# Cross-attention over all tokens: scores from the stacked rows, their maxima as rows of the stack, another order of the first stage, packed loads

## The chip, the cores and the metric

The kernel runs on all 8 cores of one Trainium2 chip. Cores 0 to 3 work on batch element 0, cores 4 to 7 on element 1; the cores exchange nothing. The metric is the device time of the slowest core, in microseconds (us). Before the change the median of three runs is 193.91 us (193.61 to 193.97).

## The reference, cut to what matters

```python
# layer 0, all 1024 tokens of a batch element; 64 context tokens; D = 256, 16 heads of 16
xq  = ada_ln(x,   cond, Wss_q,  bss_q)      # (1+scale) * layernorm + bias, scale and bias = silu(cond) @ W + b
xkv = ada_ln(ctx, cond, Wss_kv, bss_kv)
q = xq @ Wq + bq ; k, v = split(xkv @ Wkv + bkv)
x1 = x + softmax(q k^T / 4) v @ Wp + bp     # cross-attention
# layer 1: ada_ln(cond @ aff1_w + aff1_b), self-attention over the 1024 tokens, then
# cross-attention to ctx, ada_ln 2, a GELU feed-forward 256 -> 1024 -> 256
```

## The kernel before, in words

A core keeps 1024 tokens of one batch element, its own 256 first. Layer 0 and the keys and values of layer 1 are computed for all 1024 tokens, in two chunks `c` of 512; everything later for the 256 own tokens. Each engine has its own program, a fixed list in written order with waits on semaphores; nothing is planned or reordered at run time. The change lies in the first stage, up to about 70 us, which all later work waits for.

Loads: SyncE (SP) issues them in one list (lines 265 to 299), then the moves of the query stack. `ctx`, `vec` and `consts` are three loads, `x` comes in packets of 1 KB.

Start: the modulation vectors (`modulation_rows(k)` and `modulation_turn(k)` on TensorE, `take_modulation(k)` on ScalarE, `modulation(k)` on VectorE, line 1017) need a weight slice `w_ada`. k = 0 and 1 serve this stage, k = 2 serves the layer norm of layer 1. `chunk_spreads`, `chunk_centre` (line 951) and `turn_rows` (line 475) make the normalised, transposed x of a chunk; `project` (line 481) makes Q. `high` on ScalarE and `low_parts` on VectorE (line 983) split Q into a rounded part and the rest, since the products of fp32r operands are made of three terms (`PRODUCTS`: high by high, low by high, high by low).

Scores: `scores(c, i)` (line 493) multiplies 128 tokens with `kbd`, the keys spread block-diagonally over 512 columns per half of the heads, in three products for each half: six matmuls of 512 columns. `maximum(c, i)` (line 991) reduces their 1024 columns on VectorE, `turn_maxima` (line 500) transposes the four results, `take_maxima` (line 1276) copies them to SBUF as `maxT`.

Weights: `weights(c, p)`, eight per chunk, computes the transposed scores of a pair of heads once more: one matmul over a stack of 96 rows (`ka`, queries, three copies of 32 rows; `kst`, keys, line 510), and a second one (`pick` by `maxT`, line 514) that subtracts the maximum. The stack `ka` is filled by 12 DMAs per chunk from `qkT` (`stack`, issued by SP, line 288). `exponentials` (line 1281) follow, then `sum_weights` (line 522), `attend` (line 530), `divide` (a reciprocal, line 997), `spread_recips` (line 539), `take_out`, `normalise` (line 1004) and `project_out` (line 549), `add_out` and the statistics of the next layer norm. The order of these calls on TensorE is written out by hand in lines 594 to 660; weights of one chunk stand between scores of the other.

## Time and profile before

| | |
|---|---|
| profiled execution | 193.35 us, span of its slowest core 191.6 us |
| median of the runs | 193.91 us |
| TensorE busy / VectorE / ScalarE | 93% / 60% / 50% of the span |
| first weight slice landed, core 0 | 12.36 us |
| scores of chunk 0 begin, core 0 | 27.8 us |
| first reciprocal / second reciprocal | 51.70 / 65.18 us |

The profile is of one execution. The time of an execution is its slowest core's; 1.75 us of it lie outside the span. A matmul's own duration covers its whole way through the array; back to back they follow each other at a shorter distance, which the chain of waits shows (a length divided by its count). A multiplication of float32 operands is recorded as two matmuls.

### The profile page before, as it was taken

Reading aid. Unit: us, or ns where it says so; the run is one execution under the profiler, and the core shown is the slowest. Engines: PE = TensorE matmul, PEld = TensorE weight load, DVE = VectorE, ACT = ScalarE, POOL = GpSimd, SP = SyncE. Lnnn points to the kernel's source line nnn. Section 1 sums busy time; section 2 is a strip of 40 time slices with the busy share of each in tenths; the row PEclk is TensorE's granted clock in tenths of the full one; section 3 lists DMA queues with packets and bytes.
Section 4 is the critical chain, followed back from the end, with each engine's and each line's share of the span. In section 5 each row is a group of like instructions: output and inputs, shape, how many; then the busy total and the mean of one; then the engine's idle time right before and its main releaser. Section 6 shows DMA issues by size and latency. Waiting matters only on the chain.

```text
span 191.6 us, 3114 instructions; the slowest of 8 cores (187.8 to 191.6 us)
## 1 busy us (share of the span) xinstructions
PE 177.9 (93%) x1187; PEld 114.6 (60%) x1187; DVE 114.3 (60%) x263; ACT 96.1 (50%) x192; POOL 41.3 (22%) x53
## 2 busy tenths in 40 slices
PE   6639879999899999989989999999999999999994
PEld 2225448577587597656846454545444478857994
DVE  2243797544423847989899877878610126295591
ACT  3203369252353431743584899666779623441730
POOL 2120096900000201049822000000300092005000
DMA  3999947898000000151835940000000000000001
GB/s 43 193 310 308 277 146 180 214 311 213 21 0 3 0 2 0 31 137 38 204 86 110 338 160 0 0 4 0 0 4 0 2 5 0 0 0 3 0 0 55
DMA packets 7646, 16.28 MB, mean 85 GB/s; under 512 B 1392, under 2 KB 3024, under 8 KB 7120
## 3 DMA queue, kind: packets, MB, share of 16 engines
q1 hardware_dynamic: 7344, 13.99, 27.5%
q0 software_dynamic: 288, 2.10, 3.5%
q8 instruction: 9, 0.15, 0.4%
q14 instruction: 5, 0.04, 0.1%
HBM read 9.48 MB, written 0.26 MB: 51 GB/s over the span
## 4 chain that ended last, share of the span: by engine, by line
PE 81%; DVE 8%; DMA 5%; issue 2%; ACT 1%; SPq 1%; DVEq 0%
PE ps L712 11%; PE ps L722 9%; PE ps L698 8%; PE ps L481 6%; PE ps L493 6%; DMA w_ada<-in_w_ada 5%; PE ps L920 4%; PE ps L558 4%; PE ps L549 4%; PE ps L566 4%; PE ps L930 3%; PE ps L475 2%; PE ps L539 2%; PE ps L522 2%; DVE w_q L1212 2%; PE ps L510 2%
## 5 line engine op out<-in xcount | busy, mean ns | idle before, releaser
L1140 DVE TENSOR_REDUCE negmax_half<-ps 128x1 f32<-128x512 f32 x64 | 40.6, 683 | 7.7 <-PE ps L698 7.5
L1414 ACT ACTIVATE probs<-ps 128x512 f32<-128x512 f32 x64 | 34.6, 598 | 13.1 <-PE ps L712 12.4
L698 PE MATMUL ps<-ka,qm 96*128 96x512 f32 x64 | 22.8, 424 | 0.8 <-issue 0.8
L712 PE MATMUL ps<-qm,ka 97*128 97x512 f32 x64 | 23.3, 445 | 0.0
L722 PE MATMUL ps<-probs,w_ada 128*32 128x256 f32 x256 | 20.0, 390 | 0.0
L327 POOL TENSOR_TENSOR rstd<-spread,minus_half 128x4 f32<-128x4 f32 (+1 forms) x6 | 5.2, 867 | 58.3 <-DVE spread L973 43.4
L712 PEld LDWEIGHTS ps<-qm,ka 97*128 97x128 f32 x64 | 9.8, 188 | 12.5 <-ACT probs L1414 11.1
L698 PEld LDWEIGHTS ps<-ka,qm 96*128 96x128 f32 x64 | 12.0, 189 | 6.4 <-DVE negmax_half L1140 2.6
L1281 ACT ACTIVATE probs<-ps 128x512 f32<-128x512 f32 x16 | 8.5, 599 | 13.2 <-PE ps L514 13.2
L991 DVE TENSOR_REDUCE negmax<-ps 128x16 f32<-128x1024 f32 x8 | 9.7, 1224 | 6.4 <-PE ps L493 6.1
L493 PE MATMUL ps<-kbd,qkT 128*128 128x512 f32 x48 | 12.1, 397 | 1.4 <-DVE qkT L983 1.4
L566 PE MATMUL ps<-ka,pick 96*128 96x512 f32 x37 | 12.6, 420 | 0.0
L1271 ACT ACTIVATE qkT<-ps,vec 128x512 fp32r<-128x512 f32 x8 | 5.5, 687 | 13.1 <-PE ps L481 13.1
L493 PEld LDWEIGHTS ps<-kbd,qkT 128*128 128x128 f32 x48 | 8.7, 188 | 4.4 <-issue 2.7
L722 PEld LDWEIGHTS ps<-probs,w_ada 128*32 128x32 f32 x256 | 5.1, 108 | 10.3 <-issue 7.1
L1314 ACT ACTIVATE qm<-qoT,consts 32x512 fp32r<-32x512 f32 x16 | 10.9, 712 | 0.2
L1159 DVE RECIPROCAL rec_g<-ps 128x8 f32<-128x8 f32 x4 | 0.8, 205 | 14.9 <-PE ps L731 14.9
L1265 ACT ACTIVATE xT<-ps,ada_b,ada_a 128x512 f32<-128x512 f32 x8 | 5.9, 771 | 6.6 <-PE ps L475 6.6
L573 PE MATMUL ps<-xT 128*128 128x512 f32 x8 | 7.8, 1101 | 1.4 <-DVE xT L1049 1.4
L429 POOL CAST qkT<-xh 128x2048 fp32r<-128x2048 f32 x1 | 1.9, 1891 | 32.3 <-PE ps L698 32.3
L341 POOL TENSOR_TENSOR x_tok<-x_tok,bc 128x512 f32<-128x512 f32 (+1 forms) x5 | 8.5, 1703 | 0.5 <-DVE w_kv L1234 0.5
L558 PE MATMUL ps<-w_sa,xT 128*128 128x256 f32 x32 | 8.2, 382 | 0.0
(168 smaller groups left out, 319.4 us busy)
## 6 DMA issues: line engine op xcount, KB each, us to landing
ka<-qkT SPq DMA_DIRECT2D x48, 128.0 KB, 2.4
w_ada<-in_w_ada SPq DMA_DIRECT2D x4, 512.0 KB, 9.8
x_tok<-in_x SPq DMA_DIRECT2D x2, 512.0 KB, 9.0
w_sa<-in_w_sa SPq DMA_DIRECT2D x1, 1024.0 KB, 16.2
w_ca<-in_w_ca SPq DMA_DIRECT2D x1, 1024.0 KB, 7.1
xT<-in_w POOLq DMA_DIRECT2D x1, 1024.0 KB, 7.8
xh<-in_w POOLq DMA_DIRECT2D x1, 1024.0 KB, 11.1
bc<-in_bc SPq DMA_DIRECT2D x1, 768.0 KB, 15.2
```

What stands on the lines that cost most here:

```text
L341: nc.gpsimd.tensor_tensor(rows, rows, bc[:, BROAD.index(name)].unsqueeze(1).to_broadcast([P, n, D]), ALU.add).then_inc(done, 1)
L481: last = nc.tensor.matmul(bank(c, 2 + o), w[:, d, o * P:(o + 1) * P], xT[:, d, c * CH:(c + 1) * CH], start=(d == 0), stop=(d == DB - 1))
L493: last = nc.tensor.matmul(bank(c, i % 2 * 2 + d), qkT[:, l, d, at:at + P], kbd[:, 0, r, d, :], start=(k == 0), stop=(k == len(PRODUCTS) - 1))
L558: last = nc.tensor.matmul(ps[:, SA_VALUE_BANKS[c][i // 2], i % 2 * D:(i % 2 + 1) * D], xT[:, d, at:at + P], w_sa[:, 2, d, :], start=(d == ...
L566: nc.tensor.matmul(ps[:, k, :], pick[0:MAX_ROW, 0, :], ka[0:MAX_ROW, 0, 0:CH], start=True, stop=True)
L698: nc.tensor.matmul(job_bank(("scores", u)), qm[0:MAX_ROW, g, hp, s, i * P:(i + 1) * P], ka[0:MAX_ROW, 2 * g + s, h * CH:(h + 1) * CH], sta ...
L712: nc.tensor.matmul(ps[:, T_BANKS[u % len(T_BANKS)], :].rearrange("p (e n) -> p e n", e=2), ka[0:MAX_ROW + 1, 2 * g + s, kb * P:(kb + 1) * ...
L722: last = nc.tensor.matmul(ps[32 * j:32 * j + 32, PV_BANKS[g % 2], 0:OWN], v_grp[:, kb, g * HG + j, :], sa_probs[:, step % 4, j, :], start= ...
L991: nc.vector.tensor_reduce(negmax[:, c, i, :], ps[:, k:k + 2, :].rearrange("p d (h k) -> p (d h) k", k=LK), AX.X, ALU.max, negate=True).the ...
L1140: nc.vector.tensor_reduce(negmax_half[:, h, g, n:n + 1], job_bank(("scores", u)), AX.X, ALU.max, negate=True).then_inc(sa_job_taken, 1)
L1314: move = nc.scalar.activation(qm[r * PAIR:(r + 1) * PAIR, g, hp], qoT[at, MET[r]].bitcast(F32), ACT.Copy, scale=even_mask[at, hp:hp + 1])
L1414: nc.scalar.activation(to, ps[:, T_BANKS[u % len(T_BANKS)], :], ACT.Exp, scale=SCALE).then_inc(sa_exp_done, 1)
```

## The change

`scores` takes its operands from the stack: eight matmuls of 96 rows by 128 columns for 128 tokens in place of six of 512 columns, each with its own query weights. So the keys' stack `kst` is made from the keys directly (`stack_keys` on VectorE, one DMA for the middle third), `kbd` of layer 0 is gone, and the scores wait for the moves into `ka`. The moves are issued by ScalarE (4 of a chunk's 12) and SP (8). The transposed maxima are moved by a DMA from ScalarE's queue into rows 96 and 97 of `ka`, where `kst` has matching rows, so that `weights` is one matmul of 98 rows and `pick` by `maxT` is left out here. Both Q projections of a chunk follow each other. `modulation(2)` and the matmuls that feed it move from ahead of the scores to behind the first chunk's reciprocals. The small loads are packed into one, `ctx` goes to ScalarE's queue, `x` and `w_ada` are laid out contiguously, and some loads go behind the query stack's moves.

```diff
-        SS_BANK = {ADA_KV: 4, ADA_Q: 3, ADA_1: 4, ADA_2: 1}
+        SS_BANK = {ADA_KV: 4, ADA_Q: 3, ADA_1: 0, ADA_2: 1}
...
+        def queries_to_stack(queue, c, g, r):
+            tokens = slice(c * CH, (c + 1) * CH)
+            queue.dma_start(ka[r * PAIR:(r + 1) * PAIR, g * DB:(g + 1) * DB, tokens].bitcast(F32),
+                            qkT[g * PAIR:(g + 1) * PAIR, MOVED[r], :, tokens].bitcast(F32)).then_inc(ka_in[c][g], 16)
...
-            sp.dma_start(ctx_tok[0:LK, :], t["ctx"]).then_inc(ctx_in, 16)
-            sp.dma_start(vec[:], t["vec"]).then_inc(vec_in, 16)
-            sp.dma_start(consts[:], t["consts"]).then_inc(const_in, 16)
-            x_dram = t["x"].rearrange("(n p) d -> p n d", p=P)
-            sp.dma_start(x_tok[:, 0:QB], x_dram[:, 0:QB]).then_inc(x_in[0], 16)
-            sp.dma_start(w_ada[:, ADA_Q], t["w_ada"][:, ADA_Q]).then_inc(ada_in[ADA_Q], 16)
+            sp.dma_start(small[:], t["small"]).then_inc(const_in, 16)
+            sp.dma_start(x_tok[:, 0:QB], t["x"][0]).then_inc(x_in[0], 16)
+            sp.dma_start(w_ada[:, ADA_Q], t["w_ada"][ADA_Q]).then_inc(ada_in[ADA_Q], 16)
             sp.dma_start(w_q0[:], t["w_q0"]).then_inc(wq_in, 16)
-            sp.dma_start(w_ada[:, ADA_KV], t["w_ada"][:, ADA_KV]).then_inc(ada_in[ADA_KV], 16)
+            sp.dma_start(w_ada[:, ADA_KV], t["w_ada"][ADA_KV]).then_inc(ada_in[ADA_KV], 16)
+            sp.dma_start(x_tok[:, QB:TB], t["x"][1]).then_inc(x_in[1], 16)
             sp.dma_start(w_kv0[:], t["w_kv0"]).then_inc(kv0_in, 16)
             sp.dma_start(bc[:, 0, :], t["bc"][0:D].partition_broadcast(P)).then_inc(bv_in, 16)
-            sp.dma_start(x_tok[:, QB:TB], x_dram[:, QB:TB]).then_inc(x_in[1], 16)
-            sp.dma_start(w_ada[:, ADA_1], t["w_ada"][:, ADA_1]).then_inc(ada_in[ADA_1], 16)
+            sp.dma_start(w_p0[:], t["w_p0"]).then_inc(wp_in, 16)
...
+            def stack_queries(c):
+
+                for r, ready in ((2, q_high), (1, q_low)):
+                    for g in range(NG):
+                        sp.wait_ge(ready[c], DB)
+                        queries_to_stack(sp, c, g, r)
+
+            stack_queries(0)
+            sp.wait_ge(kst_made, 1)
+            sp.dma_start(kst[PAIR:2 * PAIR].bitcast(F32), kst[0:PAIR].bitcast(F32)).then_inc(kst_copied, 16)
+            stack_queries(1)
+            sp.dma_start(w_ada[:, ADA_1], t["w_ada"][ADA_1]).then_inc(ada_in[ADA_1], 16)
+            sp.dma_start(w_sa[:], t["w_sa"]).then_inc(own_in, 16)
+            sp.dma_start(w_ada[:, ADA_2], t["w_ada"][ADA_2]).then_inc(ada_in[ADA_2], 16)
+            sp.dma_start(w_ca[:], t["w_ca"]).then_inc(own_in, 16)
             sp.wait_ge(fills_made, FILL_ROWS)
+            for c in range(NC):
+                sp.wait_ge(st_full[c], NP)
             sp.dma_start(ka[MAX_ROW:MAX_ROW + 1].bitcast(F32).rearrange("r a (q n) -> r (a q) n", n=NP * L // P),
                          ones[:]).then_inc(ones_in, 16)
-            sp.dma_start(w_p0[:], t["w_p0"]).then_inc(wp_in, 16)
-            sp.dma_start(w_sa[:], t["w_sa"]).then_inc(own_in, 16)
-            stack(0, range(NG), q_high, q_low)
-            sp.dma_start(w_ada[:, ADA_2], t["w_ada"][:, ADA_2]).then_inc(ada_in[ADA_2], 16)
-            sp.dma_start(w_ca[:], t["w_ca"]).then_inc(own_in, 16)
-            stack(1, range(NG), q_high, q_low)
...
+            chunk_root(1, 1)
             low_context(0)
-            pool.wait_ge(ktx_step, 3)
-            spread_heads(0, 1, ktx_low[:, 0], kbd_low)
-            chunk_root(1, 1)
...
             def scores(c, i):
-                pe.wait_ge(q_high[c], DB)
-                pe.wait_ge(q_low[c], DB)
                 if i >= 2:
                     pe.wait_ge(max_done[c], i - 1)
                 at = c * CH + i * P
-                for d in range(DB):
-                    for k, (l, r) in enumerate(PRODUCTS):
-                        last = nc.tensor.matmul(bank(c, i % 2 * 2 + d), qkT[:, l, d, at:at + P], kbd[:, 0, r, d, :],
-                                                start=(k == 0), stop=(k == len(PRODUCTS) - 1))
+                for slot in range(NP):
+                    if i == 0 and slot % DB == 0:
+                        pe.wait_ge(ka_in[c][slot // DB], 16 * len(MOVED))
+                    last = nc.tensor.matmul(bank(c, i % 2 * 2 + slot // PB)[:, slot % PB * P:(slot % PB + 1) * P],
+                                            ka[0:MAX_ROW, slot, at:at + P], kst[0:MAX_ROW, slot, :], start=True, stop=True)
                 last.then_inc(s_full[c], 1)
...
-                pe.wait_ge(ka_in[c][k], 16 * len(MOVED))
-                nc.tensor.matmul(ps[:, WEIGHT_BANKS[c][p], :], kst[0:MAX_ROW, slot, :],
-                                 ka[0:MAX_ROW, slot, c * CH:(c + 1) * CH], start=True, stop=False)
                 if p == 0:
-                    pe.wait_ge(maxT_ready[c], 1)
-                nc.tensor.matmul(ps[:, WEIGHT_BANKS[c][p], :], pick[:, p, :], maxT[:, c, :], start=False,
+                    pe.wait_ge(max_in[c], 16)
+                nc.tensor.matmul(ps[:, WEIGHT_BANKS[c][p], :], kst[0:MAX_ROW + 2, slot, :],
+                                 ka[0:MAX_ROW + 2, slot, c * CH:(c + 1) * CH], start=True,
                                  stop=True).then_inc(st_full[c], 1)
...
             project(w_q0, 0, 0, q_full[0])
+            project(w_q0, 0, 1, q_full[0])
             pe.wait_ge(kv0_in, 16)
             pe.wait_ge(ctxT_ready, 1)
             context_keys(0)
-            project(w_q0, 0, 1, q_full[0])
-            modulation_rows(2)
             context_values(0)
-            modulation_turn(2)
-            pe.wait_ge(kbd_high, 1)
-            pe.wait_ge(kbd_low, 1)
-            for i in range(2):
-                scores(0, i)
-            pe.wait_ge(ada_ready, 3)
-            pe.wait_ge(ktx_step, 1)
-            pe.wait_ge(vtx_step, 1)
+            pe.wait_ge(ada_ready, 2)
             pe.wait_ge(xh_ready[1], 1)
             turn_rows(1)
-            for i in range(2, QB):
-                scores(0, i)
+            pe.wait_ge(ktx_step, 1)
             pe.wait_ge(xT_ready[1], DB)
             project(w_q0, 1, 0, q_full[1])
+            pe.wait_ge(vtx_step, 1)
+            project(w_q0, 1, 1, q_full[1])
+            pe.wait_ge(kst_made, 2)
+            pe.wait_ge(kst_copied, 16)
+            pe.wait_ge(kst_rows, 1)
+            for i in range(QB):
+                scores(0, i)
             turn_maxima(0)
-            project(w_q0, 1, 1, q_full[1])
-
-
-            pe.wait_ge(pick_ready, 1)
-            pe.wait_ge(kst_ready, 1)
-
+            for i in range(2):
+                scores(1, i)
             for p in range(PB):
                 weights(0, p)
-            for i in range(2):
-                scores(1, i)
+            scores(1, 2)
             pe.wait_ge(vbd_ready, 1)
             pe.wait_ge(fills_made, FILL_SUMS)
             sum_weights(0, 0)
             attend(0, 0)
-            scores(1, 2)
             for p in range(PB, PB + 2):
...
             spread_recips(0)
+            pe.wait_ge(out_taken[0], DB)
+            modulation_rows(2)
             for p in range(3):
                 weights(1, p)
+            modulation_turn(2)
             pe.wait_ge(wp_in, 16)
             project_out(0, 0)
...
             def maximum(c, i):
                 dve.wait_ge(s_full[c], i + 1)
                 k = 4 * c + i % 2 * 2
-                nc.vector.tensor_reduce(negmax[:, c, i, :],
-                                        ps[:, k:k + 2, :].rearrange("p d (h k) -> p (d h) k", k=LK),
+                nc.vector.tensor_reduce(negmax[:, c, i, :].rearrange("p (e s) -> p s e", e=2),
+                                        ps[:, k:k + 2, :].rearrange("p b (s e k) -> p (b s) e k", e=2, k=LK),
                                         AX.X, ALU.max, negate=True).then_inc(max_done[c], 1)
...
+            def stack_keys(r, src):
+
+                for k in range(PB):
+                    at = slice(k * PAIR, (k + 1) * PAIR)
                     last = nc.vector.tensor_tensor(
-                        kbd[:, 0, 0, o, :].rearrange("p (h k) -> p h k", k=LK),
-                        ktx_high[:, 0, o, :].bitcast(F32).unsqueeze(1).to_broadcast([P, HB, LK]),
-                        head_mask.unsqueeze(2).to_broadcast([P, HB, LK]), ALU.mult)
-                last.then_inc(kbd_high, 1)
+                        kst[r * PAIR:(r + 1) * PAIR, k * DB:(k + 1) * DB, :].rearrange("p d (e n) -> p d e n", e=2),
+                        src[at].unsqueeze(2).to_broadcast([PAIR, DB, 2, LK]),
+                        even_mask[at].unsqueeze(1).unsqueeze(3).to_broadcast([PAIR, DB, 2, LK]), ALU.mult)
+                last.then_inc(kst_made, 1)
...
             chunk_spreads(0, 0)
+            chunk_centre(0, 0)
             modulation(0)
-            chunk_centre(0, 0)
             modulation(1)
...
-            dve.wait_ge(const_in, 16)
-            context_keys()
             for o in range(DB):
                 low_parts(0, o, "L0_xcond_bq", q_high[0], q_low[0])
+            chunk_centre(1, 0)
             context_values(0)
-            modulation(2)
-            chunk_centre(1, 0)
-            for i in range(QB):
-                maximum(0, i)
+            dve.wait_ge(ktx_step, 2)
+            stack_keys(0, ktx_high[:, 0].bitcast(F32))
+            dve.wait_ge(ktx_step, 3)
+            stack_keys(2, ktx_low[:, 0])
             for o in range(DB):
                 low_parts(1, o, "L0_xcond_bq", q_high[1], q_low[1])
             for i in range(QB):
+                maximum(0, i)
+            for i in range(QB):
                 maximum(1, i)
             divide(0)
+            modulation(2)
             normalise(0)
...
             def take_maxima(c):
                 act.wait_ge(maxT_full[c], 1)
                 nc.scalar.activation(maxT[0:H, c, :], bank(c, 2)[0:H], ACT.Copy).then_inc(maxT_ready[c], 1)
+                act.wait_ge(maxT_ready[c], 1)
+                act.dma_start(ka[MAX_ROW:MAX_ROW + 2, :, c * CH:(c + 1) * CH].bitcast(F32),
+                              maxT[0:H, c, :].bitcast(F32)).then_inc(max_in[c], 16)
...
-            act.wait_ge(vec_in, 16)
+            act.dma_start(ctx_tok[0:LK, :], t["ctx"]).then_inc(ctx_in, 16)
+            act.wait_ge(const_in, 16)
             nc.scalar.activation(silu[:, 0], vec[:, 0:DB], ACT.Exp, scale=-1.0).then_inc(silu_step, 1)
 
-            act.wait_ge(const_in, 16)
             nc.scalar.activation(pick[:].rearrange("p n (e k) -> p n e k", e=2),
                                  ident[:, 0:H].rearrange("p (n e) -> p n e", e=2).unsqueeze(3).to_broadcast(
-                                     [P, NP, 2, LK]), ACT.Copy).then_inc(pick_ready, 1)
+                                     [P, NP, 2, LK]), ACT.Copy)
+            nc.scalar.activation(kst[MAX_ROW:MAX_ROW + 2].rearrange("r s (e n) -> r s e n", e=2),
+                                 ident[MAX_ROW:MAX_ROW + 2, MAX_ROW:MAX_ROW + 2].unsqueeze(1).unsqueeze(3).to_broadcast(
+                                     [2, NP, 2, LK]), ACT.Copy).then_inc(kst_rows, 1)
             take_modulation(0)
             act.wait_ge(ada_ready, 1)
             modulated(0, ADA_Q, 0)
             take_modulation(1)
-            high(0, 0, "L0_xcond_bq", q_full[0], q_high[0])
+            def stack_high(c):
+                act.wait_ge(q_high[c], DB)
+                for g in range(NG):
+                    queries_to_stack(act, c, g, 0)
+
+            for o in range(DB):
+                high(0, o, "L0_xcond_bq", q_full[0], q_high[0])
+            stack_high(0)
             context_keys(0)
-            high(0, 1, "L0_xcond_bq", q_full[0], q_high[0])
-            take_modulation(2)
-
-            for l, ready in enumerate((kbd_high, kbd_low)):
-                act.wait_ge(ready, 1)
-                for r in range(len(MET)):
-                    if MET[r] == l:
-                        for k in range(PB):
-                            last = nc.scalar.activation(kst[r * PAIR:(r + 1) * PAIR, k * DB:(k + 1) * DB, :],
-                                                        kbd[k * PAIR:(k + 1) * PAIR, 0, l, :, k * P:(k + 1) * P], ACT.Copy)
-            last.then_inc(kst_ready, 1)
+            modulated(1, ADA_Q, 0)
             act.wait_ge(vtx_step, 1)
             for e in range(2):
                 last = nc.scalar.activation(vbd[:, 0, :, e * DH:(e + 1) * DH],
                                             vtx[:].rearrange("p (n e k) -> p n e k", e=2, k=DH)[:, :, e, :],
                                             ACT.Copy, scale=half_mask[:, e:e + 1])
             last.then_inc(vbd_ready, 1)
-            modulated(1, ADA_Q, 0)
-            high(1, 0, "L0_xcond_bq", q_full[1], q_high[1])
+            for o in range(DB):
+                high(1, o, "L0_xcond_bq", q_full[1], q_high[1])
+            stack_high(1)
             act.wait_ge(fills_made, FILL_PADS)
             take_maxima(0)
-            high(1, 1, "L0_xcond_bq", q_full[1], q_high[1])
             exponentials(0, 0, NP)
             take_out(0, 0)
             take_out(0, 1)
+            take_modulation(2)
             take_maxima(1)
...
+        x = np.concatenate([a["x"][b, s * OWN:], a["x"][b, :s * OWN]])
+        own["x"] = x.reshape(NC, QB, P, D).transpose(0, 2, 1, 3)
         own["ctx"] = a["ctx_1024"][b]
-        own["vec"] = np.concatenate([(a[n][b] if n == "cond_1024" else a[n]).reshape(-1, P) for n, _ in VECS]).T
+        vec = np.concatenate([(a[n][b] if n == "cond_1024" else a[n]).reshape(-1, P) for n, _ in VECS]).T
+        own["small"] = np.concatenate([shape_constants(), vec], 1)
```

## Rows read from the trace of the kernel before

**Rows 1.** The profile page, chain that ended last: shares of the span.

```profile
PE 81%; DVE 8%; DMA 5%; issue 2%; ACT 1%; SPq 1%; DVEq 0%
```

**Rows 2.** All cores: us from first to last instruction, mean granted clock.

```profile
core 0: 191.6 us, clock 1.000
...
core 4: 187.8 us, clock 0.982
```

**Rows 3.** Chain of waits, core 0, 10 to 90 us: start, length, what.

```profile
2.95 9.41 DMA w_ada<-in_w_ada
...
16.29 1.97 PE ps L475 x8
...
20.07 1.72 PE ps L481 x4
...
31.68 2.75 PE ps L493 x12
...
51.70 0.97 DVE w_kv L997
...
52.80 2.02 PE ps L539 x16
...
55.06 0.23 PE ps L514
...
56.22 1.73 PE ps L549 x8
...
65.18 0.97 DVE w_kv L997
...
81.24 0.84 PE ps L461 x8
```

**Rows 4.** Timeline, core 0: start, length, engine, line, work, idle before it.

```profile
14.27 1.91 PE L573 MATMUL ps<-xT 128*128 128x512 f32 x2
...
14.86 1.38 DVE L951 TENSOR_SCALAR xh<-x_tok,mv,rstd 128x256 f32<-128x256 f32 x4
...
27.93 0.15 DVE L1017 TENSOR_TENSOR ss<-ps,vec 128x4 f32<-128x4 f32 x1
...
39.06 7.97 SPq L288 DMA_DIRECT2D ka<-qkT  x12
...
99.57 0.77 SPq L313 DMA_DIRECT2D qm<-maxT_g  x1
...
102.06 0.78 POOL L424 DMA_DIRECT2D xT<-in_w  x1 [4.66 <-DMA qm<-maxT_g]
```

**Rows 5.** By window, core 0: busy of PE, PEld, DVE, ACT, POOL; PEclk, DMA share, GB/s.

```profile
7.00:8.00 1.00, 1.00 (x2) 0.50 (x2) 0.00 (x0) 0.00 (x0) 0.00 (x0) 1.00 1.22 180
...
12.00:13.00 1.00, 0.51 (x12) 0.54 (x16) 0.05 (x1) 0.00 (x0) 0.80 (x1) 1.00 1.11 401
```

**Rows 6.** The same columns, core 4, 5 to 10 us.

```profile
5.00:10.00 5.00, 2.66 (x23) 1.30 (x22) 2.51 (x10) 1.05 (x1) 0.81 (x3) 0.84 1.06 284
```

**Rows 7.** Groups by line and form, core 0, 20 to 70 us.

```profile
L493 PE MATMUL ps<-kbd,qkT 128*128 128x512 f32 x48 | 12.1, 397 | 1.4 <-DVE qkT L983 1.4
L991 DVE TENSOR_REDUCE negmax<-ps 128x16 f32<-128x1024 f32 x8 | 9.7, 1224 | 6.4 <-PE ps L493 6.1
L1281 ACT ACTIVATE probs<-ps 128x512 f32<-128x512 f32 x16 | 8.5, 599 | 13.2 <-PE ps L514 13.2
...
L1004 DVE TENSOR_TENSOR outT<-outT,ps 128x512 f32<-128x512 f32 x4 | 2.8, 688 | 1.9 <-PE ps L539 1.8
...
L1276 ACT ACTIVATE maxT<-ps 16x512 fp32r<-16x512 f32 x2 | 1.1, 569 | 0.0
```

**Rows 8.** The columns of rows 5, core 7, 8 to 21 us.

```profile
8.00:9.00 1.00, 0.00 (x0) 0.00 (x0) 0.19 (x1) 0.00 (x0) 0.00 (x0) 1.00 0.85 136
9.00:10.00 1.00, 0.00 (x0) 0.00 (x0) 1.00 (x4) 0.00 (x0) 0.00 (x0) 0.51 0.88 168
...
20.00:21.00 1.00, 1.00 (x3) 0.19 (x1) 1.00 (x5) 0.00 (x0) 0.00 (x0) 1.00 1.01 287
```

More of the change, by code:

```diff
@@ L76, in sems @@
             return [sem(f"{name}_{k}") for k in range(n)]
-        consts = sb("consts", [NCONST])
+        small = sb("small", [NCONST + NVEC])
+        consts, vec = small[:, 0:NCONST], small[:, NCONST:NCONST + NVEC]
         ident = consts[:, C_IDENT:C_IDENT + P]
@@ L415, in bias_values @@
                     rows = v_grp[:, c * QB + i, :, 0:DH]
-                    nc.gpsimd.tensor_tensor(rows, rows, bias, ALU.add).then_inc(v_ready[c], 1)
+                    nc.gpsimd.tensor_tensor(rows, rows, bias, ALU.add).then_inc(v_ready, 1)
             bias_values(0)
@@ L565, in keep_clock @@
                 for _ in range(n):
-                    nc.tensor.matmul(ps[:, k, :], pick[0:MAX_ROW, 0, :], ka[0:MAX_ROW, 0, 0:CH], start=True, stop=True)
+                    nc.tensor.matmul(ps[:, k, :], kst[0:MAX_ROW, 0, :], ka[0:MAX_ROW, 0, 0:CH], start=True, stop=True)
             pe.wait_ge(blank_made, 1)
@@ L800, in _ @@
                     if step == LAG:
-                        for c in range(NC):
-                            pe.wait_ge(v_ready[c], QB)
+                        pe.wait_ge(v_ready, TB)
                     if step >= LAG:
@@ L851, in _ @@
                         last = nc.tensor.matmul(ps[:, 4 + 2 * i + d, :], qoT[:, l, d, i * P:(i + 1) * P],
[L852 removed]
+                                                kbd[:, r, d, :], start=(k == 0), stop=(k == len(PRODUCTS) - 1))
                     last.then_inc(cs_full, 1)
```

46 lines of the change are left out of this document (20 added, 26 removed).

## Prediction

> **What bounds the kernel now.** I read the page's chain first: TensorE holds 81% of it, DMA only 5% [rows 1]. Then the cores: they differ by 3.8 us, core 0 being the slowest, core 4 the fastest [rows 2]. The chain of core 0 says where it starts: with the first `w_ada` slice, landed at 2.95 + 9.41 = 12.36 us [rows 3]; on core 4 the bytes came at 284 GB/s between 5 and 10 us [rows 6], on core 0 at 180 in the shown microsecond [rows 5]. Behind it the chain is nearly unbroken TensorE work of the first stage to the second reciprocal at 65.18 [rows 3]. After that stage nothing is changed that has a time, so what the second reciprocal gains or loses, the end gains or loses. I therefore cut the stage in four at events that both kernels have: slice landed (12.36), first reciprocal (51.70), first `project_out` (56.22), second reciprocal (65.18), which gives 12.36, 39.34, 4.52 and 8.96 us [rows 3].
>
> **TensorE alone.** A scores matmul follows the last one at 2.75/12 = 0.229 us [rows 3]; 48 of them [rows 7] make 11.0. A `pick` matmul costs 0.23 [rows 3], 16 make 3.7. The new scores are 8 x 8 = 64 matmuls of 128 columns, a form that the trace does not have. Below: a matmul with 128 weight columns and only 64 moving ones still takes 0.84/8 = 0.105 [rows 3], and 128 columns may go under that only if these operands load faster, say half of it, 0.05. Above: two records of a full-precision matmul of 128 by 128 at 2.02/16 = 0.126 each [rows 3], 0.25. I take 0.105, the nearest in that its weights, not its columns, set it: 6.7 us. TensorE loses 11.0 + 3.7 - 6.7 = 8.0 us of work. The question is how much of that is left once the new waits are in.
>
> One page bears on the price. The Trainium skill, TensorE: Matmul & The Clock Gate, section Back-to-back issue gap, has about 81 ns for a load and matmul of 128 columns; by that the 64 would be 5.2 us, an estimate from that page. The sum would not move, as the maxima (below) set the pace at either price; no run here shows it yet.
>
> **First cut, to the slice.** One packed load replaces two ahead of `x`, and `ctx` goes to the other queue, so `w_ada` is issued at about 1.75 in place of 2.95, -1.2. `x` in 4 KB instead of 1 KB packets: with it in flight the DMA engines were as busy (share 1.22) at 180 GB/s as at 401 GB/s later (1.11) [rows 5], so something is gained there too; I give it 0.6. Bounds: -0.5 (only issue, partly lost in the queue) and -4 (core 0 gets core 4's rate, whose 284 GB/s [rows 6] bring the 1.2 MB up to this slice and what overtakes it that much earlier). Taken: -1.8. That `chunk_centre(0)` goes ahead of `modulation(0)` gives nothing: its 1.38 us (14.86 to 16.24) lie beside the warm-up matmul, 14.27 to 16.18 [rows 4], which stands ahead of the transposes at 16.29 [rows 3] in both kernels.
>
> **Second cut, slice to first reciprocal, counted from the slice.** Transposes start at 3.8 as before, the first Q projection ends at 20.07 + 1.72 - 12.36 = 9.4 [rows 3], the second, now directly behind and as long, at 11.1. `high` to 11.8. Now ScalarE issues four moves: at 0.66 each on SP (7.97/12 [rows 4]) 2.4 to 2.6 us; behind them stand `context_keys` (to 15.1), the scaled transposes of chunk 1 (16.7) and with them both projections of chunk 1, to 20.1. The bound for such an issue on ScalarE is from 0.1 up to the 0.77 of the SP's row [rows 4]; for four, a gain of 2 or a loss of 0.5. Beside it SP issues eight moves and the `kst` copy, 9 x 0.66 = 5.9 from 11.8, landing about 2.5 later: 20.2. Both meet, so scores start at about 20.2, where before they started at 15.5.
> From here VectorE sets the pace: a maximum is 1.22 us [rows 7], twice the 0.84 of eight new matmuls. It is first free at 21.7, behind `low_parts` of chunk 1; four maxima end at 26.7. Transposes 0.6, copy 0.57 [rows 7], then the new wait: maxima by DMA. The nearest row is the same kind of move, of 4 KB, in the later stage: issued at 99.57, its waiter goes at 102.06, 2.5 us [rows 4]. Bulk loads that now follow the query moves are in flight, +0.7. Weights start at 31.2; TensorE has done scores (1,0) and (1,1) by 29.5 and waits. Four exponentials (0.53 apart), sums and values to 35.6, two weights, scores (1,3) to 37.0, its maximum to 38.4, transposes and sums: first reciprocal at 40.0. Before: 39.3. So +0.7: some 6 us of TensorE work saved by then, and all of it waited away. Bounds: -2 (issues nearly free), +5.7 (0.25 us a matmul, which makes eight take 2.0 and puts TensorE ahead of the maxima, about +5, plus 0.7).
>
> **Third cut, first reciprocal to `project_out`,** 4.52 before. The calls are in one line now. Reciprocal 1.1 to the next start, `spread_recips` 1.8, and then `modulation_rows(2)`, 0.7. ScalarE's list has `take_modulation(2)` ahead of `take_maxima(1)`, although those maxima were ready about 1 us ahead of the reciprocal: copy 0.3, copy 0.57, move 2.5, in all 3.4 with the semaphores. On TensorE `weights(1, 0)` waits for it, and behind it `modulation_turn(2)` stands after three weights: 0.7 and 0.35. On VectorE `modulation(2)` stands ahead of `normalise(0)`: four small operations, the first 0.15 [rows 4], 0.6 together; then two of 0.69 [rows 7], 1.4, and 0.1. Sum 1.1 + 1.8 + 0.7 + 3.4 + 1.05 + 0.6 + 1.5 = 10.15; with 4.52 before +5.6. In the kernel before, `normalise` ran beside the first weights, and its 1.4 us were nearly covered. Bounds: +4.5 (the move lands in 1.5) and +7 (it lands in 3.5 beside loads).
>
> **Fourth cut, to the second reciprocal,** 8.96 before. Five `pick` matmuls go, 5 x 0.23 = 1.15; but exponentials at 0.6 each [rows 7] now end last, as TensorE reaches `sum_weights(1, 1)` sooner. Taken -0.4, bounds -1.15 and 0.
>
> **Sum:** -1.8 + 0.7 + 5.6 - 0.4 = +4.1. Against the profiled execution (193.35; its span 191.6 plus 1.75) that is 197.45. The median of the runs is 0.56 above that execution, so 198.0. Hidden at no cost: the `kst` rows and the ones row (ScalarE idle before the slice; the ones row is wanted in self-attention, tens of us later), `w_sa` and `w_ca` sent later (wanted behind the second reciprocal, 65.18; their 3 MB issued near 37 land before 55 even at 180 GB/s [rows 5]), `stack_keys` (done before 20 in the second cut).
>
> **Rivals.**
> *A: TensorE's time is what counts* (ends faster). The chain is 81% TensorE [rows 1], and if the waits found cover, the 8.0 us would show along with the 1.8: 184.1. My sum puts 9.8 + 4.1 = 13.9 us of waits in place of them; the kernel becomes faster from the point where less than 9.8 of them is there. For it: issues on ScalarE may be cheap, moves may land faster, core 0 may catch up core 4. Against it: in the third cut all stands in written order, with three engines in a row, and nothing can slip past. If 6 of the 13.9 fall away: 192.0.
> *B: 128 columns at 0.25 us* (the upper row). Scores would be 16 us of TensorE, 5 more than before; +5: 203.0.
> *C: TensorE's clock falls in the new waits.* Two pauses of some 2 to 3.5 us appear, before the first weights of either chunk, where all 48 scores matmuls together waited 1.4 [rows 7]. On core 7 TensorE stood from 7.2 on, and its granted clock went from 1.00 to 0.51 in the window from 9 (2.4 to 1.2 GHz) and was at 1.00 only in that from 20 [rows 8]. If that comes in the third cut, `project_out`, weights and the turn behind it, 3.5 us, double: +3.5, 201.5; at both places some 205. For it: eight cores, of which the slowest counts; against it: TensorE works right before and behind. The same page of the Trainium skill, section HAM oscillation, warns of just this, bursts between DMA waits that each start at the low clock; no row of mine shows it with the engine warm before.
>
> **How the numbers follow.** Forecast 0.50, own range 195.5 to 201; A 0.14; B 0.12; C 0.24. The lower ends of the four cuts add up to -2.65, the upper to +12.2: from 193.9 on, 191.3 to 206.1; 8 in 10 are held by 194.5 to 203.5, leaving out most of A and the top of B and C. About 0.2% (0.4 us) can be told from no change. Faster 0.13 (A and the lower tail), same 0.04, slower 0.83.
>
> **What will show it.** First slice near 10.6 on the slowest core; scores of chunk 0 near 31 and their matmuls 0.1 us apart; idle time of VectorE's maxima gone in chunk 0; TensorE idle about 2 us before the first weights of chunk 0 and 3.4 before those of chunk 1, released by the DMA into `ka`; from first reciprocal to `project_out` about 10 us, with `normalise` behind L1017's third use; clock 1.00 throughout (else C). Wrong if that cut is under 6 us, or the slice lands before 8.

## The result, and the profile after

After the change the median is 214.14 us (213.80, 214.14 and 214.51); the kernel before took 193.61 beside it. The ratio is 1.1065, 95% interval 1.1039 to 1.1091: 20.5 us slower, where 4.1 were forecast. The sign was right and the size far off.

All cores, us from first to last instruction and mean granted clock, kernel after (before: [rows 2]):

```profile
core 0: 222.6 us, clock 0.807
...
core 2: 204.8 us, clock 0.925
core 3: 210.8 us, clock 0.903
...
core 5: 210.2 us, clock 0.911
```

Cores 0, 1, 6 and 7 of the profiled execution ran at a lower clock from one end of the kernel to the other, which happened in some executions of this kernel and its variants and which the times above leave out; so I read cores 2 to 5 (in e5 cores 0 to 3, 6 and 7, in e8 cores 0 to 5, for the same reason).

The same four cuts as in the prediction, taken from the first instruction of each step in the timeline, which can start some tenths ahead of the same step in the chain of [rows 3]:

| | slice used | scores start | first weights | 1st reciprocal | `project_out` | 2nd reciprocal | cuts 2, 3, 4 | span |
|---|---|---|---|---|---|---|---|---|
| before, core 0 | 12.5 | 27.8 | 37.7 | 51.7 | 56.1 | 65.2 | 39.2, 4.4, 9.1 | 191.6 |
| after, core 2 | 8.1 | 29.1 | 44.9 | 56.7 | 68.0 | 78.5 | 48.6, 11.3, 10.4 | 204.8 |
| after, core 3 | 9.7 | 31.1 | 50.4 | 62.5 | 73.8 | 84.4 | 52.8, 11.3, 10.5 | 210.8 |

From the second reciprocal to the end it is 126.4 us before and after. The whole loss lies ahead of it. Core 3 of after against core 0 of before, the slowest each: -2.8, +13.6, +6.9, +1.4, in all +19.1 of the spans' 19.2.

The chain of waits of core 2, kernel after (start us, length us, what), answers to [rows 3]:

```profile
33.50 2.37 DVE negmax L994 x2
...
35.92 1.03 PE ps L510 x4
...
37.65 7.20 DMA ka<-maxT
...
44.90 2.08 PE ps L521 x4
46.98 1.60 PE ps L503 x8
...
52.85 0.86 PE ps L503 x8
...
56.70 0.97 DVE w_kv L1000
...
57.80 2.02 PE ps L547 x16
59.83 0.67 PE ps L459 x16
...
61.29 2.85 DMA ka<-maxT
...
64.18 1.65 PE ps L521 x3
...
68.05 3.75 PE ps L557 x8
...
78.49 0.97 DVE w_kv L1000
```

A DMA of 32 KB, the transposed maxima, now stands twice on the path: 7.20 us ahead of the first weights, 2.85 ahead of those of chunk 1. Behind the second, `project_out` (L557), 1.73 us before [rows 3], takes 3.75, and 8 scores matmuls take 1.60 at 46.98 but 0.86 at 52.85. The windows of the same core say why (busy of PE, PEld, DVE, ACT, POOL; PEclk, DMA share, GB/s):

```profile
24.00:25.00 1.00, 0.71 (x2) 0.50 (x3) 0.95 (x3) 0.72 (x3) 1.00 (x5) 0.94 0.99 287
25.00:26.00 1.00, 1.00 (x2) 0.37 (x2) 0.97 (x3) 0.00 (x0) 1.00 (x3) 0.50 1.02 211
...
34.00:35.00 1.00, 0.59 (x6) 0.45 (x5) 1.00 (x2) 0.00 (x0) 0.00 (x0) 1.00 1.06 324
35.00:36.00 1.00, 0.08 (x1) 0.09 (x2) 0.86 (x1) 0.00 (x0) 0.00 (x0) 0.56 0.90 207
...
51.00:52.00 1.00, 1.00 (x8) 0.00 (x0) 0.00 (x0) 0.00 (x0) 0.00 (x0) 0.50 0.00 0
52.00:53.00 1.00, 1.00 (x10) 0.83 (x6) 0.00 (x0) 0.35 (x1) 0.00 (x0) 0.90 0.00 0
...
61.00:62.00 1.00, 0.00 (x0) 0.00 (x0) 0.00 (x0) 0.26 (x1) 0.00 (x0) 1.00 0.00 0
62.00:63.00 1.00, 0.00 (x0) 0.00 (x0) 0.00 (x0) 0.00 (x0) 0.00 (x0) 0.72 0.06 16
```

The granted clock fell from 1.00 to 0.50 (2.4 to 1.2 GHz) three times: at 25, behind 2.8 us without a matmul (ScalarE issues its four moves, and the scaling of chunk 1's transposed x waits behind them); at 35, where scores wait for VectorE's maxima, and from there it stayed low to 52; at 62, in the wait for the second move. Groups by line and form, core 2, 20 to 80 us (busy, mean ns | idle time ahead, what ended it), beside [rows 7]:

```profile
L503 PE MATMUL ps<-kst,ka 96*128 96x128 f32 x64 | 11.3, 335 | 2.2 <-DMA ka<-qkT 1.3 <-DVE negmax L994 1.0
L994 DVE TENSOR_REDUCE negmax<-ps 128x16 f32<-128x1024 f32 x8 | 9.6, 1222 | 14.3 <-PE ps L503 14.2
L521 PE MATMUL ps<-ka,kst 98*128 98x512 f32 x16 | 7.8, 606 | 6.5 <-DMA ka<-maxT 6.5
L492 PE MATMUL ps<-xT,w_q 128*128 128x512 f32 x8 | 5.4, 834 | 2.8 <-ACT xT L1270 2.8
```

Scores and weights keep TensorE busy 19.1 us where before it was 25.6 on this core (12.1 of L493 as in [rows 7], and 13.5 of both matmuls of the weights), yet VectorE's idle time ahead of the maxima rose from 6.4 to 14.3, and 6.5 us ahead of the weights are pure wait for the move. VectorE's idle time lies ahead of the maxima of chunk 1 alone; the four of chunk 0 follow each other without a gap, as forecast (core 2, timeline: start, length, engine, line, work):

```profile
31.09 4.78 DVE L994 TENSOR_REDUCE negmax<-ps 128x16 f32<-128x1024 f32 x4
```

Why that move takes 7.2 to 9.4 us (cores 2 to 5) is seen in its packets. Kernel after, core 5, DMA from 40.6 to 46 us and from 46 to 50 (queue: packets, MB, share of 16 engines). q1 is SP's queue, q10 ScalarE's; the move was issued at 40.54 and its waiter went at 49.91:

```profile
q1 hardware_dynamic: 237, 1.29, 75.8%
...
q1 hardware_dynamic: 239, 1.17, 94.1%
q10 hardware_dynamic: 18, 0.03, 2.1%
```

Up to 46, 5.4 us from its issue, ScalarE's queue moved no packet, though nothing else was in it, while SP's queue brought the four loads issued just ahead, 3 MB: these are the loads that the change put behind the query moves. Then its 18 packets trickled through in some 3 us. Not all of that is due to the loads: the second move had nothing else in flight, and its first packet too came only 1.3 us behind its issue (61.29); its 18 packets then took 0.9 us. The window from 61.3 to 64.2, core 2, in 40 slices, shows it (a digit is the busy share in tenths):

```profile
DMA  0000000000000000012020110101100000000000
...
q10 hardware_dynamic: 18, 0.03, 3.7%
```

### The profile page after: what moved, and what is told of

Same layout as the page of the kernel before. It is cut to its first block, busy times and chain, and to the rows that moved or that the text cites. A ratio compares the mean times of both kernels' runs of the same rounds, so it can differ in the third digit from the quotient of the medians.

```text
span 222.6 us, 3093 instructions; the slowest of 8 cores (204.8 to 222.6 us)
## 1 busy us (share of the span) xinstructions
PE 197.1 (89%) x1187; PEld 127.9 (57%) x1187; DVE 116.0 (52%) x269; ACT 92.4 (42%) x181; POOL 39.4 (18%) x51
## 4 chain that ended last, share of the span: by engine, by line
PE 78%; DVE 7%; DMA 7%; ACT 4%; ACTq 2%; issue 1%; POOL 0%
PE ps L716 10%; PE ps L726 9%; PE ps L492 8%; PE ps L702 7%; DMA ka<-maxT 5%; PE ps L557 5%; PE ps L566 4%; PE ps L923 3%; PE ps L574 3%; PE ps L521 3%; PE ps L503 3%; PE ps L933 3%; PE ps L530 2%; PE ps L538 2%; PE ps L547 2%; DVE negmax L994 2%
## 5 line engine op out<-in xcount | busy, mean ns | idle before, releaser
L1289 ACT ACTIVATE probs<-ps 128x512 f32<-128x512 f32 x16 | 8.5, 598 | 27.8 <-PE ps L521 27.8
L521 PE MATMUL ps<-ka,kst 98*128 98x512 f32 x16 | 8.3, 638 | 9.4 <-DMA ka<-maxT 9.4
L503 PEld LDWEIGHTS ps<-kst,ka 96*128 96x128 f32 x64 | 12.8, 293 | 2.3 <-issue 0.8
L503 PE MATMUL ps<-kst,ka 96*128 96x128 f32 x64 | 13.5, 383 | 0.6 <-DVE negmax L994 0.6
L574 PE MATMUL ps<-ka,kst 96*128 96x512 f32 x37 | 13.0, 433 | 0.0
L492 PE MATMUL ps<-xT,w_q 128*128 128x512 f32 x16 | 10.4, 808 | 2.6 <-ACT xT L1270 2.6
L557 PE MATMUL ps<-w_p,outT 128*128 128x256 f32 x32 | 10.5, 494 | 2.0 <-DVE outT L1007 2.0
L1276 ACT ACTIVATE qkT<-ps,small 128x512 fp32r<-128x512 f32 x8 | 5.5, 687 | 16.1 <-PE ps L492 16.1
L521 PEld LDWEIGHTS ps<-ka,kst 98*128 98x128 f32 x16 | 4.3, 297 | 12.2 <-DMA ka<-maxT 9.9
L1322 ACT ACTIVATE qm<-qoT,small 32x512 fp32r<-32x512 f32 x16 | 10.9, 712 | 0.2
L557 PEld LDWEIGHTS ps<-w_p,outT 128*128 128x128 f32 x32 | 7.7, 249 | 4.2 <-issue 2.8
```

Source lines behind the costliest of these rows:

```text
L492: last = nc.tensor.matmul(bank(c, 2 + o), w[:, d, o * P:(o + 1) * P], xT[:, d, c * CH:(c + 1) * CH], start=(d == 0), stop=(d == DB - 1))
L503: last = nc.tensor.matmul(bank(c, i % 2 * 2 + slot // PB)[:, slot % PB * P:(slot % PB + 1) * P], ka[0:MAX_ROW, slot, at:at + P], kst[0:MAX ...
L521: nc.tensor.matmul(ps[:, WEIGHT_BANKS[c][p], :], kst[0:MAX_ROW + 2, slot, :], ka[0:MAX_ROW + 2, slot, c * CH:(c + 1) * CH], start=True, st ...
L557: last = nc.tensor.matmul(bank(c, 2 + i // 2)[:, i % 2 * D:(i % 2 + 1) * D], outT[:, d, at:at + P], w_p0[:, d, :], start=(d == 0), stop=(d ...
L574: nc.tensor.matmul(ps[:, k, :], kst[0:MAX_ROW, 0, :], ka[0:MAX_ROW, 0, 0:CH], start=True, stop=True)
```

## The experiments

The first four are changes of the kernel after, each alone. The kernel before ran beside every experiment, with medians of 193.4 to 193.7.

**e1: the maxima's move ahead of the bulk loads.**

```diff
+            sp.wait_ge(max_in[0], 16)
             sp.dma_start(w_ada[:, ADA_1], t["w_ada"][ADA_1]).then_inc(ada_in[ADA_1], 16)
```

> One edit to the changed kernel (214.1): the four bulk loads (3 MB) are issued only when the maxima of chunk 0 have landed in the stack. Theory Q (the maxima's DMA queues behind the loads issued up to 4 us ahead of it: 7.2 us on core 2, 9.2 on core 3, against 2.9 for chunk 1 with nothing in flight): the wait falls to about 2.9 us, the slowest cores gain 6 and some of the low clock with it, 206 to 208. Theory K (the low clock is the loss, however it came about): other pauses still lower it, 1 to 3 us gained, 211 to 213. Theory O (written order around the first reciprocal): nothing gained but what Q says, 0 if Q is wrong.

Measured: 207.33 and 207.56, 7 us less than after. Core 5, timeline (start, length, engine, line, work):

```profile
39.45 1.05 ACTq L1284 DMA_DIRECT2D ka<-maxT  x1
39.84 3.94 PE L504 MATMUL ps<-kst,ka 96*128 96x128 f32 x16 [1.10 <-DMA ka<-qkT]
...
42.36 0.34 SPq L306 DMA_DIRECT2D w_ada<-in_w_ada  x1
...
43.58 2.02 PE L522 MATMUL ps<-ka,kst 98*128 98x512 f32 x4
```

Issued at 39.45, landed ahead of 42.36 (2.9 us), no wait of TensorE left in front of the weights, but the sixteen scores matmuls ahead of them at 3.94/16 = 0.25, half clock (granted 0.50 in the window from 40 to 45). So the loads cost about 7 us, and what remains of the loss, 14 us, is something else.

**e2: matmuls as fillers** in TensorE's waits: three ahead of the Q projections of chunk 1, three behind each of `scores(0, 1)` to `scores(0, 3)`, five around the turn of the maxima, 12 ahead of the weights of each chunk. Nothing uses their results.

> The changed kernel with matmuls that write unused banks in its waits on TensorE: 3 before the Q projection of chunk 1, 3 of 512 columns behind each of scores (0,1) to (0,3), 5 around the maxima's transposes, 12 before the weights of either chunk. No wait and no transfer is changed. Theory K: granted clock back near 1.00 from 20 us on in most windows; what ran at half speed (second projection, scores (1,0) and (1,1), sums and values, project_out of chunk 0) runs at full, 5 to 7 us gained, 207 to 209, less what the fillers delay (up to 1). Theory Q: clock may rise, but the weights of chunk 0 still start when the maxima land, so under 3 us, 211 to 213.

Measured: 211.4 to 213.4, ratio 1.096 (1.0907 to 1.1013). The clock rose from 0.90-0.925 to 0.935-0.974, the time fell by 2 us only. The weights still begin at 45 to 49. On cores 0, 2, 5, 6 and 7, the slowest among them, that is when the move lands. On cores 1, 3 and 4 the last packet of the move had started at 41.7 to 42.8, and TensorE was still busy with fillers, in part or throughout at half clock (core 3, timeline):

```profile
40.22 5.43 PE L574 MATMUL ps<-ka,kst 96*128 96x512 f32 x12
45.44 1.54 PE L521 MATMUL ps<-ka,kst 98*128 98x512 f32 x4
```

So e2 doesn't give the price of the clock by itself. Where the clock held behind them, on cores 1 to 4 and 6, the way from first weights to first reciprocal took 9.1 to 9.3 us, near the 8.8 forecast, instead of 11.8; on core 7 it was 13.4, and the slowest core counts.

**e3: the order after the first reciprocal.** `take_maxima(1)` directly behind `exponentials(0)` on ScalarE, `normalise(0)` ahead of `modulation(2)` on VectorE.

```diff
             exponentials(0, 0, NP)
+            take_maxima(1)
             take_out(0, 0)
             take_out(0, 1)
             take_modulation(2)
-            take_maxima(1)
...
-            modulation(2)
             normalise(0)
+            modulation(2)
```

> The changed kernel with two moves in written order: ScalarE takes the maxima of chunk 1 (and sends them) ahead of take_out and take_modulation(2); VectorE does normalise(0) ahead of modulation(2). Theory O: the move is landed when TensorE has done modulation_rows(2), so its 3.5 us of idle time there goes, and project_out no longer waits behind modulation(2) and normalise; first reciprocal to project_out from 11.3 us to 5 to 6; with the pause the low clock at project_out goes too (another 1.5 to 2): 206 to 208. Theories Q and K without O: 213 to 214, since the loss is made before the first reciprocal.

Measured: 203.75, 204.8 and 205.6, ratio 1.0571 (1.0523 to 1.062), 9.3 us less. Core 2, timeline:

```profile
57.29 0.65 ACTq L1283 DMA_DIRECT2D ka<-maxT  x1
...
57.72 0.96 DVE L1000 RECIPROCAL w_kv<-ps 128x128 f32<-128x128 f32 x1 [1.74 <-PE ps L530]
58.82 2.02 PE L547 MATMUL ps<-w_kv,xh 128*128 128x128 f32 x16 [0.31 <-DVE w_kv L1000]
...
61.37 0.96 PE L521 MATMUL ps<-ka,kst 98*128 98x512 f32 x3
...
62.28 1.89 PE L557 MATMUL ps<-w_p,outT 128*128 128x256 f32 x8
```

The move now lies under the reciprocal and `spread_recips`; the third cut falls from 11.3 to 4.6 us on seven cores (5.1 on core 1), as good as before (4.4). With the wait its half clock goes too: three weights in 0.96 instead of 1.65, `project_out` in 1.89 instead of 3.75, and the fourth cut falls from 10.4 to 8.4, 0.7 under the kernel before.

**e4: no move of maxima.** Its wait is gone; `weights` is two matmuls again, the second `pick` by `maxT`.

> The changed kernel with its maxima subtracted as before, by a matmul of pick and maxT in each weights call, no DMA of maxima (16 matmuls more, 3.7 us of TensorE). Theory Q: both waits for the maxima's rows go (7 to 9 us and 3.5 us), against 3.7 us of work: 203 to 206, with the clock at 1.00 longer. Theory K alone: similar only if the clock stays up. If the maxima's DMA were cheap (about 2.5 us each time), it would gain about 1 us: 212 to 214.

Measured: 204.2 and 204.38, ratio 1.0549 (1.0519 to 1.058), 10 us less, though TensorE has 16 matmuls more. Second cut 44.2 to 46.9, third 8.2, fourth 10.8 (9.2 on core 2). So the row form of the maxima, meant to save 3.7 us of TensorE, costs 10 in this order of calls.

**e5: e1, e2 and e3 together.**

> The changed kernel with the three repairs at once: bulk loads issued behind the landed maxima, matmuls to unused banks in the waits, the written order around the first reciprocal. Alone they gave 207.4, 211.4 and 205.2 in place of 214.1. If they are separate losses (queue 6.7, clock 2.7, order 8.9): their sum, 214.1 - 18.3 = 195.8. If the low clock was the same loss told twice (the pauses of the other two repairs cause it), the sum is short by it: 198 to 199. A rest of 2 to 5 us over the kernel before then belongs to the scores waiting for the stack and for VectorE.

No time of it can be set beside the others. In its profile the cores named above have spans of 194.5 to 200.7, second cuts of 43.1 to 49.8, a third of 7.3. On core 1 the move, issued at 39.84, had landed by 42.75, its 18 packets alone in the queues, but the 12 fillers behind `scores(1, 1)` ran at half clock from 43.09 on, 5.43 us, and the weights began at 48.3. The fillers, made for a long wait, had become the wait; those ahead of `weights(1, 0)` likewise. Inconclusive on the sum of the three.

**e6: e4 and e3 together** (no move, better order).

> The changed kernel without the DMA of the maxima (pick by maxT as before) and with the repaired written order. Alone they gave 204.3 and 205.2. If the third cut's loss and the maxima's wait ahead of chunk 1 are one and the same 3.5 us, the order adds only what modulation(2) and normalise cost ahead of project_out (first reciprocal to project_out from 8.2 to 4.6 us): 200 to 201. If they add in full: 195.5. Left over the kernel before: late start of the scores, VectorE's pace, low clock in their gaps.

Measured: 199.46, 199.54 and 201.42, ratio 1.0336 (1.0289 to 1.0383). Second cut 44.4 to 47.6, third 5.3, fourth 9.1. With both moves gone the kernel is still 6 us slower than before, nearly all of it in the second cut: scores start 19.6 to 23.1 us behind the slice (before: 14.3 to 15.4), and they pass into half clock between 35 and 45 (granted 0.50 throughout, core 5).

**e7: the kernel before, with nothing but the packed and contiguous loads** (`small`, the layouts of `x` and `w_ada`, `ctx` on ScalarE's queue).

> The kernel before with one part of the change only: the two small loads packed in one, ctx on ScalarE's queue, x and w_ada laid out contiguously; order of the loads and everything else as before. In the profiles the first slice is used at 9.0 to 12.6 us on the eight cores before, at 7.9 to 9.7 after. If the slowest core's slice sets the time: 2 to 3 us gained, 190.7 to 191.7. If another transfer (w_kv, x of chunk 1) is late next: under 1, 193.

Measured: 190.88 to 192.09, ratio 0.9889 (0.9864 to 0.9914): 2.1 us faster. Slice used at 8.0 to 10.3 (before 9.0 to 12.6), the other cuts as before. This part of the change is a gain, and it was in the forecast's first cut.

**e8: e6 with e2's fillers.**

> As the run without the maxima's DMA and with the repaired order, plus matmuls to unused banks in the waits of TensorE. If the clock is lost in the gaps between VectorE's maxima and ahead of the second Q projection (granted 0.5 to 0.7 in the windows from 25 to 45 us), 2 to 3 us gained against it; if the fillers only stand in the way, 0 to 1 lost.

Measured: 202.94, a single time. Clock 0.958 to 0.990 on the cores named above, but third cut 8.0 instead of 5.3: 12 fillers cost 2.7 us where nothing had to be waited for. Inconclusive for the first place; a filler must fit its gap.

**e9: e6 with ScalarE's four moves of chunk 0 behind `context_keys` and `modulated(1)`.**

> The run without the maxima's DMA and with the repaired order (199.5), where ScalarE issues its four moves of chunk 0 behind context_keys and the scaled transposes of chunk 1 instead of ahead of them. If the issue on ScalarE is what delays chunk 1 (3.3 us of issue on ScalarE, TensorE idle 2.4 us before the projections of chunk 1): that pause goes, scores start 1 to 2 us earlier, 197.5 to 198.5. If the moves' landing is what the scores wait for: the same or later, 199.5 to 201.

Measured: 198.82 and 199.47, ratio 1.0293 (1.0267 to 1.032). TensorE's pause ahead of the projections of chunk 1 shrinks from 2.3 to 2.5 us in e6 to 1.0 to 1.2. Yet the clock holds there on core 2 alone; on the other seven it is at 0.50 in the projections all the same, so the issues aren't the only reason for its first fall (another pause of 1.7 us stands ahead of the transposes, in wait for VectorE). Core 4, timeline:

```profile
23.49 5.37 PE L492 MATMUL ps<-xT,w_q 128*128 128x512 f32 x8 [1.19 <-ACT xT L1271]
```

Scores start no earlier against the slice (19.4 to 22.0). The second cut is 43.0 to 46.4, at either end 1.2 to 1.4 under e6's; in time the medians are 0.4 apart and the intervals overlap, so a gain isn't shown. The run also tells what an issue costs. In the kernel after ScalarE and SP issue at the same time (core 2, timeline):

```profile
18.21 6.31 SPq L262 DMA_DIRECT2D ka<-qkT  x8
...
18.22 3.69 ACTq L262 DMA_DIRECT2D ka<-qkT  x4
```

Here SP issues the same eight moves with ScalarE's out of the way for most of them:

```profile
19.68 5.41 SPq L262 DMA_DIRECT2D ka<-qkT  x8
...
24.20 1.92 ACTq L262 DMA_DIRECT2D ka<-qkT  x3
```

**e10: e6 with small fillers** (two ahead of the projections, two behind each of `scores(0, 1)` to `scores(0, 3)`, two more ahead of the turn of the maxima, none elsewhere).

> The run without the maxima's DMA and with the repaired order (199.5), with matmuls to unused banks only where TensorE waits anyway: two ahead of the projections of chunk 1, two behind each of scores (0,1) to (0,3), two ahead of the transposes of the maxima. Clock theory: scores (1,0), (1,1) and the first four weights, which ran at half speed (0.25 us a scores matmul, 0.43 a weights matmul), run at full: 2 to 3 us gained, 196.5 to 197.5. If VectorE's pace hides it: 199 to 200.

Measured: 198.06 to 200.51, ratio 1.0293 (1.0256 to 1.033). Clock 0.956 to 0.991. Core 2, the same columns as the windows above:

```profile
35.00:40.00 5.00, 3.21 (x21) 2.27 (x20) 1.09 (x2) 0.59 (x1) 0.00 (x0) 1.00 1.07 270
```

The second cut is 42.2 to 43.6 on seven cores, where e6 had 44.4 to 47.6, so 2 to 4 us less with nothing but fillers added. From 25 to 30, in the projections, the clock is now 1.00 on all eight cores (e6: 0.50 to 1.00). From 35 to 40 it is 1.00 on cores 1, 2 and 7, with a cut of 42.2 to 42.6, but 0.50 on cores 0, 3 and 4, with some 1 us more. The slowest core had 46.1, and in time only 0.5 us shows between the medians, with overlapping intervals, where 2 to 3 were expected. On core 2, with a mean clock of 0.982, the cut is 42.2; e7's cores at 0.982 have 38.6 to 38.9. So 3.5 us of the second cut are lost to the scores from the stack and their order, at an equal mean clock.

**e11: e7 with the x of chunk 1 ahead of `w_kv` and `chunk_centre(0)` ahead of `modulation(0)`.**

> The kernel before with packed loads (191.5), plus the two other front edits of the change: x of chunk 1 ahead of w_kv, and chunk_centre(0) ahead of modulation(0). By the prediction's first cut the centre lies beside the warm-up matmul and gives nothing: 191 to 192. If it does gain: up to 1.4 us, 190.

Measured: 190.00 to 191.44, ratio 0.9857 (0.9835 to 0.9879), 2.6 us faster than before. Cores 1, 2, 3 and 6 have a second cut of 36.9 to 37.4, the others 38.4 to 38.8; in e7 all have 37.6 to 39.3. It is the fastest of all versions run, but its interval overlaps with e7's: whether the two front edits give nothing or some 0.5 us stays open.

**e12: e7 with the maxima as rows 96 and 97 of the stack, moved by DMA**, one matmul for a weight, scores and order of the kernel before.

> The kernel before with packed loads (191.5), plus one part of the change alone: the maxima go by DMA into rows 96 and 97 of the stack and weights is one matmul of 98 rows; scores, their order and modulation(2) as before; w_ada of layer 2 and w_ca are issued behind the moves of chunk 1, so that no load is in flight at the maxima's DMA. 16 matmuls go, 3.7 us. In this order the Q projection of chunk 1 (1.9 us) and, for chunk 1, sums, values and spread_recips (4.5 us) stand between the maxima and the weights, so only some 1.5 us of the move shows in chunk 0: 189 to 190. If the move costs its full time here as well: 192 to 194.

Measured: 192.46 to 194.62, ratio 0.9988 (0.9968 to 1.0008): 1.6 us more at the median than e7, with 16 matmuls (3.7 us) fewer: the move costs its full time here as well. Core 5, timeline:

```profile
33.13 1.08 ACTq L1277 DMA_DIRECT2D ka<-maxT  x1
...
36.20 1.17 PE L512 MATMUL ps<-ka,kst 98*128 98x512 f32 x4 [2.14 <-DMA ka<-maxT]
...
37.20 4.50 PE L493 MATMUL ps<-kbd,qkT 128*128 128x512 f32 x12
...
55.09 0.93 PE L512 MATMUL ps<-ka,kst 98*128 98x512 f32 x3 [1.94 <-DMA ka<-maxT]
```

Without 3 MB in front the move lands in 3.1 us and TensorE waits 2.1 and 1.9 for it. On cores 2, 3 and 5 the first of these pauses costs again through the clock: twelve scores matmuls take 4.50 us. On the other five the same wait left the clock at 1.00. Core 0, timeline:

```profile
36.35 1.17 PE L512 MATMUL ps<-ka,kst 98*128 98x512 f32 x4 [2.12 <-DMA ka<-maxT]
37.36 2.90 PE L493 MATMUL ps<-kbd,qkT 128*128 128x512 f32 x12
```

From 38 to 41, in the columns of the windows above, core 5 and then core 0:

```profile
38.00:41.00 3.00, 3.00 (x8) 2.32 (x8) 1.23 (x1) 0.77 (x2) 0.00 (x0) 0.50 0.90 210
...
38.00:41.00 3.00, 3.00 (x42) 2.33 (x45) 1.93 (x2) 0.93 (x2) 0.00 (x0) 1.00 0.85 199
```

The second pause, 1.9 us, left it at 1.00 on all eight.

## Why the prediction was wrong

Both columns count us from the slice. "Forecast" is the prediction's second cut, "measured" core 2 of the profile.

| step | forecast | measured |
|---|---|---|
| Q projections of chunk 1 done, scores start | 20.2 | 21.0 |
| four maxima done | 26.7 | 27.8 |
| first weights | 31.2 | 36.8 |
| first reciprocal | 40.0 | 48.6 |

- **First cut: right in kind, too small.** -1.8 forecast; the slice is used at 8.1 to 9.7 on cores 2 to 5 (9.0 to 12.6 before), -2.8 between the slowest cores read above. e7 shows it in the time: -2.1. That `chunk_centre(0)` gives nothing is left open by e11.
- **Second cut: the step that failed.** The term "maxima by DMA, 2.5 us, bulk loads in flight, +0.7", so 3.2 in all, measured 7.2 to 9.4. The nearest row [rows 4] was of a move with next to nothing else to transfer; I wrote down myself that 3 MB are issued right in front of this one, and priced that at 0.7. e1 gives the loads 7 us of the time. Of the 8.6 us that core 2 lies over the forecast, 4.0 are this term. Another 3.0 are the full clock that the forecast took: from first weights to first reciprocal 11.8 us instead of 8.8, at 0.50 until 52. The rest, 1.6, lies ahead of the move.
- **Start of the scores: near, partly by luck.** 21.0 for 20.2 hides errors that cancel. Both Q projections of chunk 0 were done at 9.4, where the forecast had 11.1, as it took over the pace of core 0 before, whose first transposes took 1.97 us [rows 3] and here 1.09. ScalarE's four issues took 3.69 us, not 2.4 to 2.6, and the projections of chunk 1, behind a pause of 2.8 us, then took 5.38 instead of 3.4, at half clock. e9 takes most of that pause away, without a gain that the time shows, and the half clock stays on seven cores of eight.
- **Price of 128 columns: right,** 0.86/8 = 0.107 warm (0.105 taken). At half clock it is 0.20 to 0.25, rival B's number by rival C's road. TensorE's saved time was indeed waited away.
- **Third cut: right but for the clock.** +5.6 forecast, +6.9 measured; the steps 1.1, 2.0 (1.8 taken, though [rows 3] has 2.02), 0.7 and then 3.7 to the weights (3.4 forecast) are there, three weights and the turn take 1.9 in place of 1.05 at half clock. e3 takes the cut back to 4.6.
- **Fourth cut: wrong sign.** -0.4 forecast, +1.4 measured, since `project_out` ran at half clock (+1.9). With the wait gone it came out within the bounds, 8.4 in e3, so -0.7.
- **"Clock 1.00 throughout": wrong.** Rival C (chance 0.24) came true on each of cores 2 to 5, at both places that it named and at a third, in the projections of chunk 1; at the first place the clock fell already in the waits for the maxima, before the move. Its price of 3.5 to 7 us was about right in size: 3.0 + 0.8 + 1.9 from the rows above, and the 2 to 4 between e10 and e6 for the second cut without the move. What it lacked was the 4 to 6 us of the late move on top.
- **Rival A** fell. For the 3.7 us of `pick`, e12 and e4 show it from both sides: 16 matmuls fewer, no gain. The 4.3 us of the scores weren't tried by themselves.
- Unchanged behind the second reciprocal: right, 126.4 us both times.

How the 23 us between after and e7 are made up, by times: 10 for the maxima's moves (e4), another 4.8 for the order in the third cut once they are gone (e4 to e6), and 8 for the rest (e6 to e7), which is the scores from the stack with both Q projections first. Of that last part the profiles give 0.9 in the third cut (5.3 for 4.4), 2 to 4 to the clock and 3.5 to 4.5 to the later start of the scores, less what is caught up behind it. These overlap: a wait costs itself and the clock behind it, so e1's 7, e3's 9 and e4's 10 don't add up to the loss. **Open:** scores from the stack within the order of before weren't run, so how much of the last part belongs to the moves that scores now wait for, and how much to the order, is argued from the starts alone.

## What to carry to other kernels

A DMA put on the critical path in place of a matmul is to be priced with what is in flight beside it: list what the core issues in the microseconds ahead, and hold the bulk back until the small move has landed, or start the move early enough to lie under other work. A new wait of 2 to 3 us for TensorE can be paid twice, once as time and once as half clock in the microseconds behind it, as on every core read of the kernel after and on three of eight in e12. Here work taken off TensorE was worth nothing, as it was exchanged for such waits. Where a change bundles edits, the packed loads were worth 2 us alone, and the rest hid them.
